# A quantized vision block: GpSimd keeps only the maxima over partitions in the attention

**Trace summary.** How to read it: one execution, slowest core, us unless ns; L and a number is a source line. 1 busy time by engine, 2 the same in 40 slices (tenths; PEclk the granted TensorE clock), 3 DMA queues, 4 the chain that set the end, 5 groups by cost and what they waited for, 6 DMA issues and landing times.

```text
span 323.4 us, 5792 instructions
## 1 busy us (share of the span) xinstructions
PE 249.2 (77%) x1636; PEld 154.8 (48%) x1639; DVE 179.1 (55%) x479; ACT 107.7 (33%) x239; POOL 111.8 (35%) x100
## 2 busy tenths in 40 slices
PE   3998962012546819899999999999999999999710
PEld 1884641012435404555666556655556655556410
DVE  0067369943655789473550166566666566665523
ACT  0044367915234502732434332223232233233100
POOL 8100000092120031035342245454564554654430
PEclk9799895555555878999999999999999999999975
DMA  7950000000000004400830199898898877788335
GB/s 261 283 199 0 1 0 1 0 2 0 0 0 2 0 0 138 128 2 0 287 113 2 46 309 313 249 285 255 265 303 306 257 238 236 261 294 290 67 96 149
DMA packets 19964, 45.58 MB, mean 141 GB/s; under 512 B 3735, under 2 KB 10276, under 8 KB 19950
## 3 DMA queue, kind: packets, MB, share of 16 engines
q1 hardware_dynamic: 13248, 37.87, 33.6%
q0 software_dynamic: 6032, 7.01, 10.1%
q10 hardware_dynamic: 670, 0.53, 0.6%
HBM read 42.44 MB, written 5.43 MB: 148 GB/s over the span
## 4 chain that ended last, share of the span: by engine, by line
PE 65%; DVE 16%; issue 6%; DMA 4%; ACT 3%; POOL 3%; SPq 1%; POOLq 0%; DVEq 0%
PE ps L1096 7%; PE ps L1113 7%; PE ps L1130 5%; PE ps L1136 5%; PE ps L854 4%; PE ps L1101 4%; PE ps L1120 4%; PE ps L1109 4%; PE ps L1020 3%; PE ps L884 3%; PE ps L988 2%; PE ps L1063 2%; PE ps L984 2%; DMA xp<-in_patches 2%; PE ps L987 2%
## 5 line engine op out<-in xcount | busy, mean ns | idle before, releaser
L527 POOL DMA_INDIRECT xt<-z_rows,at x28 | 30.3, 1081 | 17.6 <-issue 7.8
L1558 DVE SCALAR_TENSOR_TENSOR inner<-ps,cur,silu_g 128x464 f32<-128x464 f32 x26 | 18.1, 696 | 26.5 <-PE ps L1114 16.2
L477 POOL PARTITION_ALL_REDUCE gm<-am x10 | 4.6, 464 | 80.2 <-DVE am L1440 13.8
L537 POOL DMA_INDIRECT sums_low<-yrow,at x13 | 20.6, 1582 | 33.1 <-DVE yrow L1566 33.1
L756 ACT ACTIVATE xT<-ps 128x256 f32<-128x256 f32 x26 | 10.0, 383 | 56.6 <-PE ps L1063 56.6
L532 POOL DMA_INDIRECT sums_up<-yrow,at x13 | 20.7, 1589 | 17.3 <-ACT cur L777 15.8
L764 ACT ACTIVATE silu_g<-ps 128x464 f32<-128x464 f32 x26 | 14.5, 557 | 29.3 <-PE ps L1114 20.0
L844 PE MATMUL ps<-idle 128*128 128x512 bf16 x58 | 17.5, 462 | 8.6 <-DVEq L1443 7.0
L1096 PE MATMUL ps<-b_gu,xT 128*128 (+1 forms) x52 | 23.6, 576 | 0.3 <-issue 0.3
L1513 DVE TENSOR_TENSOR one_hot<-place,slot_b 96x1152 bf16<-96x1152 bf16 x16 | 21.6, 1347 | 3.6 <-issue 3.6
L1114 PE MATMUL ps<-s_gu,xT 128*64 128x464 f32 x52 | 23.0, 565 | 0.0
(11 more groups left out here) (250 smaller groups left out, 564.0 us busy)
## 6 DMA issues: line engine op xcount, KB each, us to landing
b_gu<-in_w_gate_up SPq DMA_DIRECT2D x14, 696.0 KB, 5.7
s_gu<-in_w_gate_up SPq DMA_DIRECT2D x13, 696.0 KB, 4.2
b_d<-in_w_down SPq DMA_DIRECT2D x13, 384.0 KB, 6.5
s_d<-in_w_down SPq DMA_DIRECT2D x13, 384.0 KB, 5.9
xp<-in_patches SPq DMA_DIRECT2D x6, 288.0 KB, 9.9
sh_gu<-in_ws_gu SPq DMA_DIRECT2D x2, 696.0 KB, 11.5
sums_low<-zrow POOLq DMA_DIRECT2D x1, 1008.0 KB, 6.5
sh_d<-in_ws_down SPq DMA_DIRECT2D x2, 384.0 KB, 13.1
```

Source lines behind the costliest of these rows:

```text
L527: pool.indirect_dma_start(xt[:, j, :], None, z_rows[:, :], bass.IndirectOffsetOnAxis(at[:, j:j + 1], 0), bounds_check=last_x, oob_is_err=F ...
L537: pool.indirect_dma_start(sums_low[:, :], bass.IndirectOffsetOnAxis(at[:, 3:4], 0), yrow[:, 1, :], None, bounds_check=last_low, oob_is_err ...
L1558: dve.scalar_tensor_tensor(inner[:, j, :], ps[:, UP_BANKS[j], 0:INNER], cur[:, j:j + 1], silu_g[:, j, :], ALU.mult, ALU.mult).then_inc(inn ...
```

**Timings so far.**

| | us |
|---|---|
| median of 3 runs | 326.31 (324.06 to 327.51) |
| the profiled execution's own time | 325.2 |
| its span in the profile | 323.4 |
| PE busy | 249.2 |
| DVE busy | 179.1 |
| POOL (GpSimd) busy | 111.8 |
| ACT (ScalarE) busy | 107.7 |

**Reference program.**

```python
def fake_quant(x, bits=8):
    qmax = float(2 ** (bits - 1) - 1)
    scale = jnp.maximum(jnp.max(jnp.abs(x)), 1e-08) / qmax
    q = jnp.clip(jnp.round(x / scale), -qmax, qmax) * scale
    return x + jax.lax.stop_gradient(q - x)
...
qkv = jnp.einsum('bsd,ed->bse', x, wq_in)
q, k, v = jnp.split(qkv, 3, axis=-1)
q = fake_quant(to_heads(q)); k = fake_quant(to_heads(k)); v = fake_quant(to_heads(v))
scores = jnp.einsum('bhqd,bhkd->bhqk', q, k) / jnp.sqrt(jnp.float32(Dh))
scores = fake_quant(scores)
attn = fake_quant(jax.nn.softmax(scores, -1))
ctx = jnp.einsum('bhqk,bhkd->bhqd', attn, v)
ctx = fake_quant(ctx.transpose(0, 2, 1, 3).reshape(B, S, D))
y = jnp.einsum('bsd,ed->bse', ctx, wq_out)
r = fake_quant(y) + fake_quant(x)
...
h = h + _L0_attn_ref(_layernorm(h), w_in, w_out)
h = h + _L0_ffn_ref(_layernorm(h), ...)
```

**Patch.** The products of v with the head masks become scaled copies on ScalarE: each adds minus the rounding constant times the mask and scales by the mask, so the separate rounding of v is gone with it. They are issued in two groups of three, one before the exponentials' table load and one between the shifts and the exponentials. All eight differences and all eight products with the row factors are on DVE. In the attention GpSimd is left with `all_max`.

```diff
-DVE_PAIRS, POOL_PAIRS = 2, 3
-
-DVE_DIFFS = 5
+DVE_PAIRS = 2
...
             all_max(6)
-            pool.wait_ge(consts_b, 4)
-
-            for kc in range(2):
-                pool.wait_ge(v_rounded, kc + 1)
-                pool.tensor_tensor(v_rep[:, kc, :, :].rearrange("p b (a k) -> p b a k", a=REP),
-                                   v_q[:, kc, :].rearrange("p (b k) -> p b k", b=IMAGES).unsqueeze(2).to_broadcast([HALF, IMAGES, REP, SEQ]),
-                                   headv_b[:].rearrange("p (a k) -> p a k", a=REP).unsqueeze(1).to_broadcast([HALF, IMAGES, REP, SEQ]),
-                                   ALU.mult).then_inc(vrep_ready, 1)
-
-            for p in range(DVE_DIFFS, PAIRS):
-                pool.wait_ge(s_shift, p - DVE_PAIRS + 1)
-                pool.wait_ge(s_top, p + 1)
-                src = s[:, p, :].rearrange("p (h k) -> p h k", h=HEADS)
-                pool.tensor_tensor(src, src, row[:, 0, p * HEADS:(p + 1) * HEADS].unsqueeze(2).to_broadcast([128, HEADS, SEQ]), ALU.subtract).then_inc(s_diff_by_pool, 1)
             all_max(7)
-            for p in range(PAIRS - POOL_PAIRS, PAIRS):
-                pool.wait_ge(factor_ready, 1)
-                src = s[:, p, :].rearrange("p (h k) -> p h k", h=HEADS)
-                pool.tensor_tensor(src, src, row[:, 2, p * HEADS:(p + 1) * HEADS].unsqueeze(2).to_broadcast([128, HEADS, SEQ]), ALU.mult).then_inc(a_by_pool, 1)
             all_max(8)
...
             act.wait_ge(v_shift, 1)
-            for kc in range(2):
-                act.activation(v_q[:, kc, :], qkv[:, 4 + kc, :], ACT.Identity, bias=minus_magic[0:HALF, :]).then_inc(v_rounded, 1)
-
+
+            def v_of_heads(kc):
+
+                for a in range(REP):
+                    act.activation(v_rep[:, kc, :, a * SEQ:(a + 1) * SEQ], qkv[:, 4 + kc, :].rearrange("p (b k) -> p b k", b=IMAGES), ACT.Identity,
+                                   bias=minus_head[:, a:a + 1], scale=cst[0:HALF, C_HEADV + a * SEQ:C_HEADV + a * SEQ + 1]).then_inc(vrep_ready, 1)
+
+            act.wait_ge(consts_b, 4)
+            v_of_heads(0)
             act.activation(spare[:], zrow[0:1, 0:1], ACT.Exp)
             act.wait_ge(scaled, 5)
             for p in range(DVE_PAIRS, PAIRS):
                 act.activation(s[:, p, :], s[:, p, :], ACT.Identity, bias=magic[:, :], scale=col(S_I)).then_inc(s_shift, 1)
+            v_of_heads(1)
             for p in range(PAIRS):
-                if p < DVE_DIFFS:
-                    act.wait_ge(s_diff, p + 1)
-                else:
-                    act.wait_ge(s_diff_by_pool, p - DVE_DIFFS + 1)
+                act.wait_ge(s_diff, p + 1)
                 act.activation(s[:, p, :], s[:, p, :], ACT.Exp, scale=col(S_S)).then_inc(e_done, 1)
...
                 for kc in range(2):
-                    pe.wait_ge(vrep_ready, 2)
+                    pe.wait_ge(vrep_ready, 2 * REP)
...
-            dve.tensor_copy(headv_b[:], cst[0:HALF, C_HEADV:C_HEADV + REP * SEQ]).then_inc(consts_b, 1)
+            dve.tensor_scalar(minus_head[:], cst[0:HALF, C_HEADV:C_HEADV + REP * SEQ].rearrange("p (a k) -> p a k", a=REP)[:, :, 0], -MAGIC, None, ALU.mult).then_inc(consts_b, 1)
...
-                if p <= DVE_DIFFS:
-
-                    src = s[:, p - 1, :].rearrange("p (h k) -> p h k", h=HEADS)
-                    dve.wait_ge(s_top, p)
-                    dve.tensor_tensor(src, src, heads(row, 0, p - 1), ALU.subtract).then_inc(s_diff, 1)
+                src = s[:, p - 1, :].rearrange("p (h k) -> p h k", h=HEADS)
+                dve.wait_ge(s_top, p)
+                dve.tensor_tensor(src, src, heads(row, 0, p - 1), ALU.subtract).then_inc(s_diff, 1)
...
-                if p < PAIRS - POOL_PAIRS:
+                if p < PAIRS:
                     src = s[:, p, :].rearrange("p (h k) -> p h k", h=HEADS)
                     ins = dve.tensor_tensor(src, src, heads(row, 2, p), ALU.mult)
...
-                    if p - 1 >= PAIRS - POOL_PAIRS:
-                        dve.wait_ge(a_by_pool, p - PAIRS + POOL_PAIRS)
-                    elif p >= 2:
+                    if p >= 2:
                         dve.wait_ge(a_scaled, p - 1)
```

More of the change, by code:

```diff
@@ L197, in vit_tower @@
             qk = qkv[:, 0:4, :]
-            v_q = attn("v_q", [HALF, 2, TOKENS], BF16)
+            minus_head = attn("minus_head", [HALF, REP])
             v_rep = attn("v_rep", [HALF, 2, IMAGES, REP * SEQ], BF16)
@@ L209, in vit_tower @@
             headk_b = attn("headk_b", [HALF, HEADS_HALF * SEQ], BF16)
-            headv_b = attn("headv_b", [HALF, REP * SEQ], BF16)
             c_t = attn("c_t", [128, PAIRS, D])
@@ L290, in vit_tower @@
         qk_shift, kblk_ready, q_ready = sem("qk_shift"), sem("kblk_ready"), sem("q_ready")
-        v_scaled, v_shift, v_rounded = sem("v_scaled"), sem("v_shift"), sem("v_rounded")
+        v_scaled, v_shift = sem("v_scaled"), sem("v_shift")
         vrep_ready, v_turned, vblk_ready = sem("vrep_ready"), sem("v_turned"), sem("vblk_ready")
@@ L294, in vit_tower @@
         s_shift, s_diff, e_done, a_ready = sem("s_shift"), sem("s_diff"), sem("e_done"), sem("a_ready")
-        s_diff_by_pool = sem("s_diff_by_pool")
-        a_scaled, factor_ready, a_by_pool = sem("a_scaled"), sem("factor_ready"), sem("a_by_pool")
+        a_scaled, factor_ready = sem("a_scaled"), sem("factor_ready")
         aT_done, aT_ready, c_done, c_shift, c_ready = sem("aT_done"), sem("aT_ready"), sem("c_done"), sem("c_shift"), sem("c_ready")
```

**Estimate beforehand.** The prediction took a chain of short DVE, ScalarE and GpSimd operations, 52 to 94 us, to delay the expert stage. Gains of 5.0, 3.5, 2.1 and 2.2 sum to 12.8: 326.3 less 12.8 is 313.5 us, range 310.5 to 317.

**Outcome.** Change in run time: -3.3%.

The changed kernel takes 314.81 us, the median of 4 runs (313.59 to 315.84); the kernel before took 325.19 us on the same chip (4 runs, 322.93 to 327.51). The ratio is 0.967, with a 95% interval of 0.962 to 0.972: 3.3% faster.

A forecast was written before the change was run, and what follows sets the result against it.

The forecast's parts named there:

- a change between maxima and elementwise work costs GpSimd 6 to 7 us: GpSimd in the attention: each switch between maxima and elementwise work costs 6 to 7 us; the change removes all four.
- the row for the reciprocals' maximum is ready 5.0 us sooner: Front of the softmax chain: DVE's row for this maximum ready near 71.6 us instead of 76.56, gain 5.0 us.
- the reciprocals' maximum then starts at once, 3.5 us more: GpSimd before the reciprocals' maximum: the wait ending with "issue", 3.50 us, disappears, a gain of 3.5 us.
- from the factor of the rows to the row for the context's maximum 2.1 us less: DVE makes all eight products and roundings, below TensorE's and ScalarE's pace: about 10.4 us instead of 12.5.
- the context's maximum starts at once, 2.2 us: GpSimd behind the softmax: the wait before the next maximum, 2.20 us of issue, disappears, a gain of 2.2 us.
- TensorE's clock does not rise in time: Stage behind the attention: 14 us of matmuls at 1.00 take double, about 327 us; slower was given 0.02.
- every microsecond of the chain delays the expert stage: Between 52 and 94 us no weight stream runs; chain delays pass to the expert stage, TensorE busy without a gap.

**Why the prediction was right.**

The forecast was 313.5 us, from a saving of 12.8 us in the attention; measured were 314.81 us. In the traces, the stretch from the scores' maximum over partitions to the context's (GpSimd's maxima in front of and behind the softmax) fell from 38.68 to 27.06 us, 11.6 less.

The main cause. The change takes GpSimd's four changes between maxima over partitions and elementwise work out of the attention's chain, together with the work that stood between them. A change costs 6.8 to 7.3 us toward elementwise work and 5.9 us back (6.25 in one run), counted from the end of the operation before, for 128x1 as for 128x432. With the old work left on GpSimd, two maxima replaced by a subtraction of zero (which leaves out the maximum over the partitions) and so three of the four changes gone from the chain, the kernel took 319.81 us, ratio 0.979 against 0.967 for the whole change, and in the trace 6.1 of the 11.6 us were saved. The other 5.5 us need the work itself to leave: 3.7 are the first change with 9.2 us of GpSimd work in series behind it, in front of the reciprocals' maximum; 1.8 are GpSimd's and DVE's products beside each other. How the 3.7 us divide between that first change and the work stays open, as no kernel had the work without any change.

Conversely, with all work moved and the four changes kept in their places by operations of 128x1, the kernel took 317.52 us, only 2.7 us more in the trace than the changed kernel. The costs of the changes and of the work are not simply added up. In front of the reciprocals' maximum the two changes alone lasted 7.3 and 5.9 us and nearly fitted into the 15.2 us in which DVE is at work anyway, so they cost 0.7 us; with 9.2 us of work between them, as in the kernel before, that maximum started 22.71 us behind the scores' instead of 15.16.

Step by step:

- Forecast: a change between maxima and elementwise work costs GpSimd 6 to 7 us. It was read from idle times of the kernel before that mostly ended with "issue", that is, with no releaser that the profile shows. Right: one product of 128x1 behind a maximum started after 6.83 us, and one held back until DVE's row was ready put the next maximum 5.88 us later and the total 5.9 us up, 319.90 against 313.99 us. The Trainium skill, GPSIMD Engine Reference, § 2.1 Instruction dispatch, says that MODIFY_POOL_CONFIG can load new code for GpSimd, and that the first call to freshly loaded code pays about 6 us more, with no instruction in the profile that shows it. The trace agrees with 5.9 us for the way back and shows 0.9 to 1.4 more for the way to elementwise work; that the gap is a load of code no run here shows.
- Forecast: the row for the reciprocals' maximum is ready 5.0 us sooner. Measured 4.1: from the start of the scores' maximum it took 15.08 us instead of 19.21. This is the term that was mis-sized. The forecast let the row sums end right behind ScalarE's exponentials, but DVE was the later one. It ends its eighth difference at 69.07 us of the changed kernel's span and only then makes eight row sums in 4.09 us, until 73.16, while ScalarE's exponentials end at 71.72. ScalarE's copies of v took 0.79 us each and not 0.72, without effect, as DVE ended last.
- Forecast: the reciprocals' maximum then starts at once, 3.5 us more. Measured 3.4, from 3.50 to 0.08 us.
- Forecast: from the factor of the rows to the row for the context's maximum 2.1 us less. Measured 1.9, 10.58 us instead of 12.51. As forecast, TensorE and ScalarE set the pace: ScalarE's copies out of PSUM follow each other in 0.95 us, and DVE's last rounding ends 3.8 us before that row is ready.
- Forecast: the context's maximum starts at once, 2.2 us. Measured 2.1.
- Named as the strongest risk: TensorE's clock does not rise in time, about 327 us. It rose in time. In the three stretches of 16 us that follow the context's maximum, the granted clock was 0.66, 0.79 and 1.00 before and 0.70, 0.68 and 1.00 after, and everything behind that maximum took 227.7 us after 227.4.
- Forecast: every microsecond of the chain delays the expert stage. Right by the same 227.4 and 227.7 us. The reason given, TensorE busy without a gap until the end, holds only for part of the stage: before the change it was busy for 59.73 of the 60 us from 180 us on, but for 66.86 of the 83 us from 240 us on.

The sum of the four terms is 4.1 + 3.4 + 1.9 + 2.1, about 11.6 us. It counted only what ended last. The four idle times together, 26.0 us, would have promised more than double.

Luck had a part in how close the number came. The forecast subtracted 12.8 from 326.3 us, the median of three runs; with the fourth the kernel before has 325.19, and the same saving gives 312.4. The medians differ by 10.4 us, 1.2 less than the traces' 11.6; this rest stays open and is smaller than the spread of either kernel's own runs (322.93 to 327.51 and 313.59 to 315.84 us).

**What to carry to other kernels.**

Look for idle time of GpSimd that ends with "issue" next to a maximum over partitions, and ask the trace for that line: a change between the maximum and elementwise work cost 6 to 7 us there, however small the work. Keep one kind on GpSimd for as long as other engines wait for it, or put the change where GpSimd stands idle anyway: a product of 128x1 right behind a maximum, with 14.8 us of idle time behind it, cost nothing. When work moves from GpSimd to DVE, count DVE's chain anew to its end, the row sums behind the differences included.

**What the runs showed that was not expected.**

GpSimd's elementwise work also slows DVE, by up to about the time that GpSimd's own operation lasts. With the products of v on GpSimd (3.3 to 3.6 us each) and all else on DVE, a difference of DVE took 3.18 us and the next two 3.70 together, instead of 0.60 each, while the row maxima between them kept their 0.59 us. The Trainium skill, SBUF — State Buffer, § SBUF: two separate sides, says that a pair of ports which DVE and GpSimd share is held exclusively, for the whole instruction, by whichever starts first: a GpSimd operation, or a DVE operation that is in a 2-port mode or has two SBUF inputs (these only against a GpSimd operation that reads SBUF). The trace agrees, in which the differences, with two inputs, waited and the reductions, with one, did not. One input alone does not keep a DVE operation free of it: beside GpSimd's products with the row factors a rounding, with one SBUF input, took 1.09 instead of 0.38 us. Whether the rounding runs in a 2-port mode no run here shows. The kernel before missed the conflict by its order: its last difference on DVE ended at 64.69 us and GpSimd's first product of v began at 65.00. Its products with the row factors, held back by the change of kind until 87.38, found DVE's own long over.
